# Four fills of probabilities added up by GpSimd before TensorE's product with ones, two loads on another queue, and new orders of all engines, in a two-layer transformer on eight cores

## The chip, the cores and the metric

The kernel runs on all 8 cores of one Trainium2 chip. Each core computes one of eight sequences of 512 tokens of 128 features, with the same weights, and the cores exchange nothing. The metric is the device time in microseconds of the slowest core.

## The reference, cut to what matters

```python
x = x + L0_attn(layernorm(x))      # attention with rotary angles, then h + ffn(layernorm(h))
x = x + L0_moe(layernorm(x))       # 8 experts of 128 -> 256 -> 128, the top two of each token
x = x + L1_attn(layernorm(x))      # attention, plus attention to every 128th key
x = x + L1_experts(layernorm(x))   # 8 experts of 128 -> 128, the top two of each token

def attention(q, k, v):            # 16 heads of 8 features
    mask = (j <= i) & (i - j <= 128)
    scores = where(mask, (q @ k.T) * scale, -inf)
    probs = softmax(scores)        # exp(scores - max) / sum(exp(scores - max))
    return probs @ v
```

The change touches how the sum in that softmax, its denominator, is formed, in both layers.

## The kernel before

**Tiles.** The 512 tokens of a core are four tiles J = 0 to 3 of 128 queries. L is the layer (0 or 1). The window of 128 keys before each query makes a tile J of 1 to 3 look at eight or nine blocks of 32 keys.

**The steps of attention.** For each tile TensorE first computes plain scores in fills of three heads, of which VectorE takes the row maxima (steps `max(L,J,f)` on both engines, lines 618 and 629 and line 1130). ScalarE (`max_high`) and TensorE (`max_rows`, line 638) turn the maxima into four extra rows of the queries. Then TensorE computes the scores again with keys along the partitions, the maxima subtracted (`exp(L,J,i)`, lines 656 and 661): three fills for tile 0, five fills of up to 512 columns for each later tile, in two banks. ScalarE's `exp(L,J,i)` (line 965) writes the exponentials of each fill to one of three buffers of `probs`, so the fourth fill waits until TensorE has read the first. TensorE's `pv(L,J,i)` multiplies a fill by the values (line 680) and by 0/1 columns `head_sum` (line 683), which adds up the probabilities per head: the denominators. Both go to one bank, 4 or 5, and accumulate over the fills. Each later fill has two of four groups of products with the values, and one group of four products with ones. A product of float32 has two records in the trace, so such a group has eight.

**After it.** VectorE takes the reciprocal (`recip`, line 1136) and multiplies (`divide`, line 1141). TensorE projects (`out`, line 703), VectorE adds the residual (line 1149) and takes mean and variance (lines 1153 and 1158), GpSimd computes the inverse root (`rstd_tile`, lines 1351 and 1352), VectorE normalizes (`norm_tile` or `norm`, line 1052), and TensorE turns the tile (`turn_tile` line 708, `turn_half` line 518) for the next stage.

**Orders.** Nothing is scheduled at run time. Each of PE, ACT, DVE and POOL has a written list of steps and runs it strictly in that order; semaphores carry each dependence between engines. A step that waits holds all steps behind it on its engine. The lists are the tables `PE_ORDER`, `ACT_ORDER`, `DVE_ORDER` and `POOL_ORDER`.

**GpSimd's other work.** It multiplies key blocks by a head's mask (`blocks_pool`, line 1374), prepares the first residual (`base`, line 1367), splits the experts' weights into two float16 parts (`split_m1`, lines 1381 to 1383, three instructions of 128x512 for each of four parts; `split_we` alike), adds `h_plus_x` (line 1424), `x2` (line 1429) and the last experts (`joined`, line 1438).

**Loads.** SP starts most loads on its queue. ScalarE's queue carries the identity, the rotary table, `front_q`, then tiles 2 and 3 of the input (the third piece of `xin`) and a float16 identity (`in_identh`). VectorE's `half_stats(0,2)` waits for that third piece; `spread` on TensorE (line 561) waits for `in_identh`.

## Time and profile before

| | us |
|---|---|
| median of 3 runs (136.13 to 136.67) | 136.63 |
| the profiled execution | 135.68 |
| its span on the slowest core, core 1 | 133.9 |
| spans of the eight cores | 132.5 to 133.9 |
| PE busy | 123.2 |
| DVE busy | 102.9 |
| ACT busy | 77.1 |
| POOL busy | 56.4 |

The span reaches from the first to the last instruction of a core; the execution's time has 1.8 us around it. An engine's busy time leaves out waits. The clock granted to TensorE is 0.998 to 1.000 of full speed on all cores.

### The profile page before, as it was taken

Reading aid. Unit: us, or ns where it says so; the run is one execution under the profiler, and the core shown is the slowest. Engines: PE = TensorE matmul, PEld = TensorE weight load, DVE = VectorE, ACT = ScalarE, POOL = GpSimd, SP = SyncE. Lnnn points to the kernel's source line nnn. Section 1 sums busy time; section 2 is a strip of 40 time slices with the busy share of each in tenths; the row PEclk is TensorE's granted clock in tenths of the full one; section 3 lists DMA queues with packets and bytes.
Section 4 is the critical chain, followed back from the end, with each engine's and each line's share of the span. In section 5 each row is a group of like instructions: output and inputs, shape, how many; then the busy total and the mean of one; then the engine's idle time right before and its main releaser. Section 6 shows DMA issues by size and latency. Waiting matters only on the chain.

```text
span 133.9 us, 5362 instructions; the slowest of 8 cores (132.5 to 133.9 us)
## 1 busy us (share of the span) xinstructions
PE 123.2 (92%) x2235; PEld 91.5 (68%) x2235; DVE 102.9 (77%) x305; ACT 77.1 (58%) x182; POOL 56.4 (42%) x116
## 2 busy tenths in 40 slices
PE   7994888899899999999999999889999999999991
PEld 2361564677687986889999896635886978684461
DVE  1248988888683877988989979898898983966793
ACT  0644968988156655443343356937998555562280
POOL 7405405649969980378201300610039932026240
PEclk9999999999999999999999999999999999999999
DMA  4799960000000000000000000000000000000001
GB/s 107 158 209 405 328 219 6 5 10 7 5 5 0 5 0 0 5 0 0 5 0 2 0 0 5 0 5 0 5 5 0 7 5 5 0 7 20 5 0 59
DMA packets 2792, 5.39 MB, mean 40 GB/s; under 512 B 434, under 2 KB 1970, under 8 KB 2508
## 3 DMA queue, kind: packets, MB, share of 16 engines
q1 hardware_dynamic: 2028, 4.56, 11.3%
q10 hardware_dynamic: 740, 0.48, 1.5%
q8 instruction: 18, 0.29, 0.8%
q14 instruction: 6, 0.05, 0.1%
HBM read 4.78 MB, written 0.26 MB: 38 GB/s over the span
## 4 chain that ended last, share of the span: by engine, by line
PE 69%; DVE 13%; DMA 6%; ACT 4%; issue 3%; POOL 2%; ACTq 1%; DVEq 0%
PE banks L788 11%; PE banks L656 7%; PE banks L774 7%; PE banks L680 7%; DMA xin<-x_dram 6%; PE banks L618 6%; PE banks L683 6%; PE banks L661 2%; PE banks L561 2%; PE banks L726 2%; PE banks L719 2%; DVE a L1315 2%; PE banks L720 2%; DVE maxima L1130 2%; PE banks L838 2%
## 5 line engine op out<-in xcount | busy, mean ns | idle before, releaser
L1130 DVE TENSOR_REDUCE maxima<-banks 128x3 f32<-128x480 f32 (+2 forms) x44 | 25.5, 609 | 3.1 <-PE banks L629 2.8
L965 ACT ACTIVATE probs<-banks 128x512 f32<-128x512 f32 (+1 forms) x36 | 20.0, 582 | 9.5 <-PE banks L661 6.0
L1374 POOL TENSOR_SCALAR k_blocks<-k_q_rows,in_small 96x256 f16<-96x256 f16 (+1 forms) x20 | 9.0, 465 | 29.8 <-ACT k_q_rows L876 29.8
L618 PE MATMUL banks<-k_blocks,k_q_rows 96*32 96x480 f16 (+4 forms) x224 | 17.0, 303 | 2.1 <-DVE maxima L1130 1.0
L680 PE MATMUL banks<-probs,v_blocks 128*32 128x32 f32 (+3 forms) x448 | 16.2, 236 | 0.6 <-issue 0.6
L788 PE MATMUL banks<-in_m,moe_hidden 128*128 128x128 f32 x128 | 16.6, 277 | 0.0
L987 ACT ACTIVATE moe_tanh<-banks 128x512 f32<-128x512 f32 x16 | 9.6, 598 | 11.0 <-PE banks L774 10.8
L788 PEld LDWEIGHTS banks<-in_m,moe_hidden 128*128 128x128 f32 x128 | 15.3, 192 | 0.7 <-issue 0.7
L683 PE MATMUL banks<-probs,in_small 128*32 128x128 f32 (+3 forms) x304 | 15.6, 265 | 0.0
L1351 POOL TENSOR_SCALAR ve<-mv 128x1 f32<-128x1 f32 (+1 forms) x17 | 3.3, 196 | 26.8 <-DVE mv L1158 16.2
L876 ACT ACTIVATE k_q_rows<-banks 96x512 f16<-96x512 f32 (+2 forms) x23 | 11.7, 534 | 4.8 <-PE banks L561 3.2
L656 PEld LDWEIGHTS banks<-k_q_rows,k_blocks 100*128 100x128 f16 x224 | 10.9, 98 | 4.0 <-issue 1.3
L656 PE MATMUL banks<-k_q_rows,k_blocks 100*128 100x128 f16 (+3 forms) x224 | 13.5, 199 | 0.2
L774 PE MATMUL banks<-ft_pair,m_pair 128*128 128x256 f16 x96 | 12.6, 273 | 0.4 <-DVE moe_hidden L1249 0.4
L680 PEld LDWEIGHTS banks<-probs,v_blocks 128*32 128x32 f32 x448 | 11.2, 109 | 2.2 <-issue 1.1
L618 PEld LDWEIGHTS banks<-k_blocks,k_q_rows 96*32 96x32 f16 x224 | 7.4, 95 | 7.1 <-issue 4.7
L1249 DVE SCALAR_TENSOR_TENSOR moe_hidden<-moe_tanh,banks 128x512 f32<-128x512 f32 x16 | 10.7, 679 | 0.7 <-ACT moe_tanh L987 0.6
L1352 POOL TENSOR_TENSOR rs<-ve,minus_half 128x1 f32<-128x1 f32 (+1 forms) x17 | 10.5, 619 | 1.4
L629 PE MATMUL banks<-in_masks 128*32 128x192 bf16 (+1 forms) x144 | 10.6, 238 | 0.0
L774 PEld LDWEIGHTS banks<-ft_pair,m_pair 128*128 128x128 f16 x96 | 9.0, 98 | 2.0 <-issue 0.5
L1260 DVE SCALAR_TENSOR_TENSOR acc<-banks,cw,acc 128x128 f32<-128x128 f32 x28 | 8.5, 344 | 1.3 <-PE banks L788 0.9
L683 PEld LDWEIGHTS banks<-probs,in_small 128*32 128x32 f32 x304 | 9.2, 110 | 0.0
(175 smaller groups left out, 267.9 us busy)
## 6 DMA issues: line engine op xcount, KB each, us to landing
in_m<-w_m SPq DMA_DIRECT2D x2, 1024.0 KB, 12.4
in_dense<-w_dense SPq DMA_DIRECT2D x1, 612.0 KB, 8.7
in_we<-w_we SPq DMA_DIRECT2D x1, 512.0 KB, 15.2
in_second<-w_second SPq DMA_DIRECT2D x1, 328.0 KB, 14.9
in_masks<-w_masks SPq DMA_DIRECT2D x1, 272.0 KB, 7.2
out_dram<-a SPq DMA_DIRECT2D x4, 64.0 KB, 1.6
in_front_q<-w_front_q ACTq DMA_DIRECT2D x1, 192.0 KB, 3.9
in_front_k<-w_front_k SPq DMA_DIRECT2D x1, 130.0 KB, 2.8
```

The lines of the kernel that those rows point to most:

```text
L618: pe.matmul(o[:, :, 0:blocks, :], kq[0:PAIR, hg, 1, KB * qb:KB * (qb + 1)], kd[0:PAIR, hg, k0:k0 + blocks, first:first + n, :].rearrange(" ...
L629: mm = pe.matmul(o[:, :, 0:5:4, :], own, mask_q[:, 0:n, :, :], start=False, stop=True, skip_group_check=True)
L656: pe.matmul(b[:, col:col + q], kd[0:ROWS, hg, kb].rearrange("p h k -> p (h k)"), kq[0:ROWS, hg, 1, P * J + q0:P * J + q0 + q], start=(n == ...
L680: pe.matmul(o[KB * hg:KB * (hg + 1), q0:q0 + q], vb[:, kb, hg], p[:, col:col + q], start=(i == 0 and n < HG), stop=False, skip_group_check ...
L683: mm = pe.matmul(o[KB * hg:KB * (hg + 1), P + q0:P + q0 + q], head_sum, p[:, col:col + q], start=False, stop=True, skip_group_check=True)
L774: mm = pe.matmul(pair(2 + u % 2)[:, m], m1p[:, a, at:at + P], fp3[:, b, tok(H)], start=(n == 0), stop=(n == 2))
L788: mm = pe.matmul(bank(u % 2)[:, P * j:P * (j + 1)], hs[:, u % HS, m, P * j:P * (j + 1)], IN["m2"][:, 2 * e + m], start=(m == 0), stop=(m = ...
L876: return act.activation(o, i, ACT.Copy)
L965: act.activation(probs[:, n_fill % 3, 0:n], bank(2 + n_fill % 2)[:, 0:n], ACT.Exp, scale=SCALE).then_inc(s_exp, 1)
L1130: dve.tensor_reduce(mx[:, J, heads[0]:heads[0] + n], bank(n_fill % 2)[:, 0:wide * n].rearrange("p (a b) -> p a b", a=n), AX.X, ALU.max).th ...
L1249: dve.scalar_tensor_tensor(hs[:, u % HS], mth[:, u % 2], 1.0, pair(2 + u % 2), ALU.add, ALU.mult).then_inc(s_hs, 1)
L1352: return pool.tensor_tensor(r[:, tiles], ve[:, n, tiles], minus_half[:, 0:tiles.stop - tiles.start], ALU.pow)
```

## The change

Every fill of a later tile had its own group of products with ones. Now only the fifth fill has it. GpSimd adds up fills 0 to 3 of each later tile in float32, by three new steps `presum(L,J,i)`, i = 1 to 3, each a sum of 128x512, and TensorE multiplies that one sum by the ones behind its fifth fill, after a wait for the third `presum`. Tile 0 is as before. `probs` has six buffers for three. The third piece of `xin` and `in_identh` are started by SP, behind the second piece of `xin`. All four orders are new.

```diff
+NPROBS = 6
+CHAIN = 4
-        probs = sb("probs", [P, 3, 512])
+        probs = sb("probs", [P, NPROBS, 512])
+        psum_t = sb("probs_summed", [P, 2, P * HG])
             sp.dma_start(xin[:, til(1, 0)], x_v[:, til(1, 0)]).then_inc(s_xin[1], 16)
+            sp.dma_start(xin[:, til(2, 0)], x_v[:, til(2, 0)]).then_inc(s_xin[2], 16)
+            load("identh")
             load("small")
...
-            act.dma_start(xin[:, til(2, 0)], x_v[:, til(2, 0)]).then_inc(s_xin[2], 16)
-            act.dma_start(IN["identh"][:], src["identh"]).then_inc(s_in["identh"], 16)
...
             def pv(L, J, i):
...
+                if J and i < CHAIN:
+                    mm.then_inc(s_pv, 1)
+                    return
                 for hg, col, q0, q in SUMS[J][i]:
                     mm = pe.matmul(o[KB * hg:KB * (hg + 1), P + q0:P + q0 + q], head_sum, p[:, col:col + q],
                                    start=False, stop=True, skip_group_check=True)
+                if J and i == len(EXP[J]) - 1:
+                    pe.wait_ge(s_psum, done("presum", L, J, CHAIN - 1))
+                    for hg, col, q0, q in SUMS[J][i]:
+                        mm = pe.matmul(o[KB * hg:KB * (hg + 1), P + q0:P + q0 + q], head_sum, psum_t[:, J % 2, col:col + q],
+                                       start=False, stop=True, skip_group_check=True)
...
             def exp(L, J, i):
-                if n_fill >= 3:
-                    act.wait_ge(s_pv, done("pv", *FILLS[n_fill - 3]))
+                if n_fill >= NPROBS:
+                    before = FILLS[n_fill - NPROBS]
+                    act.wait_ge(s_pv, done("pv", *before))
+                    if before[1] and before[2] < CHAIN:
+                        act.wait_ge(s_psum, done("presum", *before[:2], max(before[2], 1)))
...
+            def presum(L, J, i):
+
+                fill = done("exp", L, J, i) - 1
+                pool.wait_ge(s_exp, fill + 1)
+                if i == 1:
+                    if L or J > 2:
+                        pool.wait_ge(s_pv, done("pv", *((L, J - 2) if J > 2 else (L - 1, J + 2 if J < 2 else 2)), len(EXP[1]) - 1))
+                    first = probs[:, (fill - 1) % NPROBS]
+                else:
+                    pool.wait_ge(s_psum, done("presum", L, J, i - 1))
+                    first = psum_t[:, J % 2]
+                pool.tensor_tensor(psum_t[:, J % 2], first, probs[:, fill % NPROBS], ALU.add).then_inc(s_psum, 1)
```

A line or two of a table, as the other lines are of the same kind:

```diff
-    blocks_pool(0,2,3) split_gates(0) split_gates(1) rstd_tile(1,0) split_m1(0) split_m1(1) rstd_tile(1,1) base(1)
+    split_m1(0) blocks_pool(0,2,3) presum(0,1,1) rstd_tile(1,0) presum(0,1,2) presum(0,1,3) split_m1(1) split_gates(0)
```

**GpSimd, from the key blocks of tiles 2 and 3 in layer 0 to the inverse root of tile 1.** Before:

```order
L1374 TENSOR_SCALAR k_blocks<-k_q_rows,in_small 96x8x32 x4
L1381 TENSOR_SCALAR gate_pairs<-in_dense 128x8
L1382 TENSOR_SCALAR in_dense<-in_dense 128x8
L1383 TENSOR_TENSOR gate_pairs<-in_dense,gate_pairs 128x8
L1381 TENSOR_SCALAR gate_pairs<-in_second 128x8
L1382 TENSOR_SCALAR in_second<-in_second 128x8
L1383 TENSOR_TENSOR gate_pairs<-in_second,gate_pairs 128x8
L1351 TENSOR_SCALAR ve<-mv 128x1
L1352 TENSOR_TENSOR rs<-ve,minus_half 128x1
```

Now, where line numbers are 17 higher (`probs_summed` is the sum of fills):

```order
L1391 TENSOR_SCALAR k_blocks<-k_q_rows,in_small 96x8x32 x4
L1459 TENSOR_TENSOR probs_summed<-probs 128x512
L1368 TENSOR_SCALAR ve<-mv 128x1
L1369 TENSOR_TENSOR rs<-ve,minus_half 128x1
L1459 TENSOR_TENSOR probs_summed<-probs_summed,probs 128x512 x2
L1398 TENSOR_SCALAR m_pair<-in_m 128x512
L1399 TENSOR_SCALAR in_m<-in_m 128x512
L1400 TENSOR_TENSOR m_pair<-in_m,m_pair 128x512
```

The sums of tile 1 stand around the inverse root of tile 0, and a part of the experts' weights has moved ahead of the key blocks.

**GpSimd, the sums of tiles 2 and 3 in layer 0**, up to the inverse root of `rstd(2,0)` (`ve` and `rs` of 128x2) that the turn ahead of the first experts needs:

```order
L1459 TENSOR_TENSOR probs_summed<-probs_summed,probs 128x512
L1441 TENSOR_TENSOR xh<-xin,h 128x128
L1459 TENSOR_TENSOR probs_summed<-probs_summed,probs 128x512
L1459 TENSOR_TENSOR probs_summed<-probs 128x512
L1459 TENSOR_TENSOR probs_summed<-probs_summed,probs 128x512
L1368 TENSOR_SCALAR ve<-mv 128x2
L1369 TENSOR_TENSOR rs<-ve,minus_half 128x2
L1459 TENSOR_TENSOR probs_summed<-probs_summed,probs 128x512
```

Four sums stand ahead of that inverse root here, and the last one of tile 3 right behind it.

**TensorE, the end of tile 3 of layer 0.** Before (L518 is `turn_half(2,0)`, L774 the first expert, L708 `turn_tile(1,2)`):

```order
L680 MATMUL banks<-probs,v_blocks 32x64 x8
L683 MATMUL banks<-probs,in_small 32x128 x4
L680 MATMUL banks<-probs,v_blocks 32x32 x4
L680 MATMUL banks<-probs,v_blocks 32x96 x4
L683 MATMUL banks<-probs,in_small 32x128 x4
L518 MATMUL banks<-in_ident,nrm 128x128 x2
L680 MATMUL banks<-probs,v_blocks 32x128 x4
L683 MATMUL banks<-probs,in_small 32x128 x4
L708 MATMUL banks<-in_ident,nrm 128x128
L774 MATMUL banks<-ft_pair,m_pair 128x256 x6
```

Now:

```order
L688 MATMUL banks<-probs,v_blocks 32x64 x8
L719 MATMUL banks<-in_dense,attended 128x128
L526 MATMUL banks<-in_ident,nrm 128x128 x2
L688 MATMUL banks<-probs,v_blocks 32x32 x4
L688 MATMUL banks<-probs,v_blocks 32x96 x4
L688 MATMUL banks<-probs,v_blocks 32x128 x4
L694 MATMUL banks<-probs,in_small 32x128 x4
L699 MATMUL banks<-probs_summed,in_small 32x128 x4
L790 MATMUL banks<-ft_pair,m_pair 128x256 x6
```

The turn now stands ahead of the last two fills, and the turn of tile 2 behind the first expert.

## Rows read from the trace of the kernel before

**Rows 1.** Windows: stretch, length, busy time of PE, PEld, DVE, ACT, POOL, then clock and DMA

```profile
54.00:85.00 31.00, 30.88 (x263) 27.54 (x261) 27.55 (x91) 14.56 (x32) 10.36 (x22) 1.00 0.01 2
92.00:110.40 18.40, 18.40 (x518) 14.54 (x510) 16.06 (x35) 14.35 (x31) 8.62 (x14) 1.00 0.02 4
124.40:131.90 7.50, 6.47 (x44) 3.96 (x42) 6.92 (x32) 3.43 (x14) 1.81 (x4) 1.00 0.04 11
```

**Rows 2.** Waits: engine and line, who was waited for: us in total, times, longest

```profile
ACT probs L965 <- PE banks L683: 3.2, 4, 1.2
```

**Rows 3.** Timeline of TensorE, tile 2 of layer 0: start, length, engine, line

```profile
38.56 0.39 PE L683 MATMUL banks<-probs,in_small 128*32 128x128 f32 x8
38.78 0.40 PE L680 MATMUL banks<-probs,v_blocks 128*32 128x96 f32 x16
```

**Rows 4.** DMA issues: queue, count, KB each, median us from issue to landing

```profile
xin<-x_dram SPq DMA_DIRECT2D x2, 64.0 KB, 2.8
xin<-x_dram ACTq DMA_DIRECT2D x1, 128.0 KB, 8.0
```

**Rows 5.** Timeline of the start; in brackets the idle time before, and who ended it

```profile
6.47 0.46 PE L534 MATMUL banks<-features,in_front_k 128*128 128x128 f32 x2
6.64 0.34 DVE L1052 TENSOR_SCALAR nrm<-xin,mv,rs 128x128 f32<-128x128 f32 x1 [0.95 <-POOL rs L1352]
7.71 0.69 DVE L1067 TENSOR_TENSOR rope_t<-banks,cos_sin 128x512 f32<-128x512 f32 x1 [0.72 <-PE banks L538]
10.30 0.49 DVE L1039 BATCH_NORM_STATS2 st<-xin 128x6 f32<-128x128 f32 x2 [1.44 <-DMA xin<-x_dram]
10.99 0.39 DVE L1079 TENSOR_TENSOR k_q_pairs<-k_q,k_q_pairs 128x256 f16<-128x256 f32 x1
```

**Rows 6.** Groups by form, GpSimd, two inputs: busy us, mean ns of one, idle before

```profile
L1383 POOL TENSOR_TENSOR m_pair<-in_m,m_pair 128x512 f16<-128x512 f32 x4 | 4.6, 1160 | 0.3
L1424 POOL TENSOR_TENSOR xh<-xin,h 128x128 f32<-128x128 f32 x4 | 1.7, 450 | 0.0
L1429 POOL TENSOR_TENSOR x2b<-acc,in_second 128x256 f32<-128x256 f32 x2 | 1.4, 717 | 0.0
```

**Rows 7.** Timeline of GpSimd, layer 0

```profile
21.26 1.57 POOL L1374 TENSOR_SCALAR k_blocks<-k_q_rows,in_small 96x128 f16<-96x128 f16 x4 [6.37 <-ACT k_q_rows L876]
...
24.01 1.57 POOL L1367 TENSOR_SCALAR a<-xin,mv,rs 128x128 f32<-128x128 f32 x2
28.77 1.83 POOL L1374 TENSOR_SCALAR k_blocks<-k_q_rows,in_small 96x256 f16<-96x256 f16 x4 [3.19 <-ACT k_q_rows L876]
...
31.91 0.19 POOL L1351 TENSOR_SCALAR ve<-mv 128x1 f32<-128x1 f32 x1
32.75 0.62 POOL L1381 TENSOR_SCALAR m_pair<-in_m 128x512 f16<-128x512 f32 x1
...
48.57 0.71 POOL L1352 TENSOR_TENSOR rs<-ve,minus_half 128x2 f32<-128x2 f32 x1
```

**Rows 8.** Timeline of VectorE, a normalization at the time of GpSimd's row at 32.75

```profile
32.80 0.64 DVE L1052 TENSOR_SCALAR nrm<-h,mv,rs 128x128 f32<-128x128 f32 x1 [0.41 <-POOL rs L1352]
39.50 0.35 DVE L1052 TENSOR_SCALAR nrm<-h,mv,rs 128x128 f32<-128x128 f32 x1 [0.42 <-POOL rs L1352]
```

**Rows 9.** Timeline of TensorE, the turn and the first expert

```profile
50.37 0.44 PE L518 MATMUL banks<-in_ident,nrm 128*128 128x128 f32 x2
...
51.47 0.88 PE L774 MATMUL banks<-ft_pair,m_pair 128*128 128x256 f16 x6
```

**Rows 10.** Timeline of VectorE from the last normalization to the end

```profile
124.38 0.34 DVE L1052 TENSOR_SCALAR nrm<-x,mv,rs 128x128 f32<-128x128 f32 x1 [0.74 <-POOL rs L1352]
125.17 0.36 DVE L1227 TENSOR_SCALAR picked<-in_small,top_places 128x8 f32<-128x8 f32 x2
126.69 0.23 DVE L1234 TENSOR_TENSOR picked<-picked 128x8 f32<-128x8 f32 x2
131.55 0.29 DVE L1302 TENSOR_TENSOR a<-a,h 128x128 f32<-128x128 f32 x1
```

More of the change, by code:

```diff
@@ new lines @@
+    pv(1,1,2) max(1,3,2) out(1,0) exp(1,1,4) exp(1,2,0) max(1,3,3) max(1,3,4) exp(1,2,1) exp(1,2,2) pv(1,1,3)
+    pv(1,1,4) pv(1,2,0) pv(1,2,1) turn_tile(4,0) exp(1,2,3) exp(1,2,4) max(1,3,5) out(1,1) pv(1,2,2) max_rows(1,3)
+    pv(1,2,3) pv(1,2,4) exp(1,3,0) gate_bias logits(0) exp(1,3,1) turn_tile(4,1) exp(1,3,2) expert(0,0) exp(1,3,3)
+    exp(1,3,4) logits(1) out(1,2) expert(0,1) pv(1,3,0) pv(1,3,1) pv(1,3,2) pv(1,3,3) pv(1,3,4) turn_tile(4,2)
+    expert(1,0) out(1,3) expert(1,1) expert(2,0) logits(2) turn_tile(4,3) expert(2,1) expert(3,0) logits(3)
```

158 lines of the change are left out of this document (78 added, 80 removed).

## The prediction

> **What bounds the kernel now.** I read the page first (all engines at full clock, TensorE busy for 92% of the span), then the windows by stage, then the waits, and last the timelines of the places that the change moves.
>
> The windows [rows 1] show three kinds of stage. In the experts of layer 0 (54 to 85) and in the attention of layer 1 (92 to 110.4) TensorE is busy to the last tenth, while VectorE has 3.4 and 2.3 us free. TensorE sets the time there. In the last 7.5 us VectorE is busy for 6.92 and TensorE is no longer the bound. At the start a load sets the time: VectorE sits idle for 1.44 us until the third piece of the input lands at 10.3, and the step behind it, at 10.99, is what the first scores wait for [rows 5]. A smaller wait lies in the ring of three buffers: ScalarE's exponentials waited 3.2 us in all for TensorE's products with ones [rows 2].
>
> The execution read here took 135.68 us. My sum is made of differences, so I take them from that execution and apply them to the median, 136.63, which is 0.95 higher.
>
> **Part 1: the products with ones.** One group of four (eight records) starts at 38.56 and the next work at 38.78 [rows 3]: 0.22 us, though each record is shown as 0.39, since records overlap. Each later tile loses three of its five groups: fills 0 to 3 lose theirs, and one for the sum is added. Six later tiles make 18 groups, 18 x 0.22 = 4.0 us, half in each layer. What of it counts depends on what is late next.
>
> **Part 2: GpSimd's additions.** Eighteen of 128x512, float32. The trace of before has no such instruction. From below, one pass with a single input over 512 columns takes 0.62 [rows 7]. A difference of two inputs over 512 columns takes 1.16 [rows 6], and the step from 0.45 at 128 to 0.72 at 256 columns, carried on, gives 0.72 + 2 x 0.27 = 1.25. I take 1.2, between the two rows nearest in kind and size. The upper end is 1.6: VectorE may hold GpSimd as GpSimd holds it (part 3).
>
> In layer 0 these do not fit beside the rest for free. GpSimd has, from the key blocks of tile 1 (start 21.26 before, and 20.3 if the start gains 1.0, part 4), one chain without gaps up to the inverse root that the turn of the first experts needs. In the new order: key blocks 1.6; a base, 1.0 + 1.6; a part of the weights, 0.62 + 0.62 + 1.16 = 2.4; key blocks 1.8; 8 additions, 9.6; two more parts of the weights, 4.8; two inverse roots of one tile at 0.84 (31.91 to 32.75), 1.7; the small weights, three instructions at 0.2, 0.6; two sums of 0.45, 0.9; the inverse root of two tiles, 0.7 + 0.3 = 1.0 [rows 6, 7]. That is 27.0, with 0.3 for gaps, and I allow 0.5 for a wait for tile 1's variance: 20.3 + 27.8 = 48.1. Before, the same root ended at 49.28 [rows 7]. So GpSimd becomes the bound of this stage.
>
> Behind it: VectorE normalizes two tiles, 0.65 and 0.3 more if GpSimd's addition right behind the root holds it (part 3), to 49.1. The turn takes 0.37 and ends at 49.5. Then TensorE has fill 3 (0.22) and fill 4 (0.22, and twice 0.22 for ones) of tile 3, 0.9 us, and the first expert starts at 50.4. Before it started at 51.47 [rows 9]: **1.1 us earlier**, of which the start's 1.0 is a part, not an addition. TensorE alone would have come there at 51.47 - 1.0 - 9 x 0.22 = 48.5, so 1.9 us of its gain are lost to waiting for GpSimd. The turn of tile 2 is moved behind that expert, 0.2 (half of the turn of two tiles), which leaves 0.9.
>
> In the experts nothing changes in amount, and TensorE carries the 0.9 through. One part of the weights moves behind the gates. The seventh expert needs it, at 50.4 + 6 x 31.0 / 16 = 62 [rows 1]. From 48.1 on GpSimd has an addition, two roots, the small weights, the gates' four small steps, two sums and this part ahead of that, 1.2 + 1.7 + 0.6 + 0.8 + 0.9 + 2.4 = 7.6 of 13.9 us, so it is hidden, unless the marks come very late; then it costs what it is late.
>
> In layer 1 GpSimd has room: 8.62 of 18.4 busy [rows 1], and 6 x 1.2 = 7.2 are added there, while two parts of the last weights have moved ahead of it. TensorE is the bound, so the groups count in full: tiles 1 and 2, 6 x 0.22 = **1.3**; tile 3, 3 x 0.22 = **0.7**. The third addition of tile 3 is hidden: behind the fourth fill TensorE has another fill, a projection, an expert and four products with values, some 3 us, against 0.6 for the exponential and 1.2 for the addition.
>
> **Part 3: who waits for whom anew.** TensorE's fifth fill waits for GpSimd's third addition, and behind it in TensorE's order stands all the rest; that wait is in the chain above. ScalarE's ring of six takes away its 3.2 us of waits, but ScalarE is no bound, so I cost it at nothing. The price of GpSimd beside VectorE is in one pair of rows [rows 7, 8]: the normalization at 32.80 took 0.64 while GpSimd's pass ran from 32.75 to 33.37, and the same one at 39.50 took 0.35. It ended 0.07 after GpSimd's pass. I take 0.3, the measured excess, for the normalization at the turn. Its bounds are nothing and, if an addition holds it to its end, 0.9. The Trainium skill, SBUF — State Buffer, section "SBUF: two separate sides", has it as an exclusive lock held for the whole instruction, the other engine blocked. This row agrees as far as it goes, and by that rule the first expert would start 0.6 later; the rest of what it would do is a rival below.
>
> **Part 4: the start.** ScalarE started the third piece at 10.3 - 8.0 = 2.3, and its 128 KB took 8.0 us; the two pieces of 64 KB on SP's queue took 2.8 at the median [rows 4]. SP will start it at about the same time, and twice the bytes at twice the 2.8 land near 7.9. VectorE then takes its moments in the 0.5 us that it has before the rotation. But TensorE's first projection now stands behind the second turn, which waits for the normalization ending at 6.98. Before, projection to rotation took 7.71 - 6.47 = 1.24 [rows 5]. Now it starts at 7.15, the rotation at 8.4, 0.7 later than before, and the step that was held until 10.99 comes 2.3 after the start of the rotation less the wait, at 10.0 (rotation, sum, ScalarE's rounding, each as before). Gain **1.0**, bounds: nothing below 10.3 for the load, see rivals. The mask of keys has to wait for a base on GpSimd now, until some 11.2, and is needed at 11.5, so it is hidden by 0.3.
>
> **Part 5: the end.** VectorE is filled from its last normalization (124.38) to 131.84 [rows 10]. The new order puts six small instructions behind that normalization that stood ahead of it: two marks (0.36), two sums (0.23) [rows 10], a maximum and a gate at the mean 6.92 / 32 = 0.22 each [rows 1]: **1.0 us back**. They leave idle time ahead of the normalization, where VectorE waited anyway.
>
> **Sum.** 0.9 + 1.3 + 0.7 - 1.0 = 1.9. So 136.63 - 1.9 = **134.7** (a profiled execution near 133.8).
>
> **Rivals.**
> TensorE's gain in full: GpSimd's chain is not as tight as I laid it, since steps ahead of it come earlier. The junction gains 1.0 + 2.0 - 0.2 = 2.8 instead of 0.9, and the sum is 3.8: 132.8. For it: TensorE had waits of its own there. Against: every link of GpSimd's chain has a row. Chance 0.20.
> VectorE held to the end of each addition: 0.6 at the turn, and up to 0.9 at three other normalizations that stand right before an addition (tile 0 of layer 0, tiles 0 and 1 of layer 1). Half of the latter, with the 2.3 us that VectorE has free: 0.9 more. The sum falls to 0.4: 136.2. By the rule of the Trainium skill on the lock (the same page and section) this is the case. Chance 0.14.
> **Slower:** the addition is dear. Eight stand ahead of the root of the turn, each 0.1 above 1.2 puts the experts back by 0.8, and above 1.44 (8 x 0.24 = 1.9) the change loses. At 1.6 it is 134.7 + 3.2 = 137.9. For it: GpSimd's rows were taken when VectorE was not always busy. Against: a mean of 1160 ns over four at four different times [rows 6]. Chance 0.12.
> The third piece lands late after all, near 10.3: its moments now stand ahead of the rotation, so the first scores come 1.4 later than before instead of 1.0 sooner. 134.7 + 2.4 = 137.1. Chance 0.06.
> The change does not free TensorE: the products with ones ran in the shadow of other waits. Then only the start is left, and the end takes it back: 136.6. Against it rows 3, where work follows every 0.22 us. Chance 0.06.
> My forecast keeps 0.42.
>
> **How the numbers follow.** About 0.5% (0.7 us) can be told from no change here. Faster by more than that (below 135.95) are the forecast but for 0.02, the first rival, and 0.05 of the second: 0.65, and I add 0.05 from a mild case of dear additions. Within 0.5%: 0.14, from the second and fifth rivals. Slower: 0.16. The range goes from the first rival's 132.8, a little beyond it to 132.6, to 136.8, which takes in the second and the fifth and leaves out most of the dear additions and the late load.
>
> **What would show it.** An addition of 1.16 to 1.25 us; GpSimd busy without a gap from 20 to 48 us; the turn ahead of the first expert waiting for VectorE behind GpSimd's root, with TensorE idle for over a microsecond; the first expert at 50.4. The first scores 1.0 sooner, the third piece landed before 8. In the last tile no wait of TensorE for GpSimd. From VectorE's last normalization to its last sum 8.5 us instead of 7.5. Wrong would be: TensorE without idle time before the first expert (then the first rival), normalizations of over 1.0 us (the second), additions above 1.4 (the third).

## The result: slower by 2.1%

| | before | after |
|---|---|---|
| median, us | 136.44 | 139.55 |
| lowest and highest of its 4 runs | 136.13, 136.67 | 138.70, 142.27 |
| the profiled execution | 135.68 | 138.73 |
| spans of the eight cores | 132.5 to 133.9 | 134.8 to 136.9 |
| POOL busy, slowest core | 56.4 | 79.5 |

The ratio is 1.021, interval 1.012 to 1.030. Runs in a slower state of the chip, such as that of 142.27 us (one die long, at a lower clock), are in no ratio, and e5 and e7 below have too few others for one. The prediction said 134.7, faster: wrong in sign. The cores of after, with their span and mean granted clock:

```profile
core 0: 136.6 us, clock 0.999
core 1: 134.9 us, clock 0.998
core 2: 136.9 us, clock 0.999
core 3: 135.0 us, clock 1.000
core 4: 134.8 us, clock 1.000
core 5: 136.7 us, clock 1.000
core 6: 136.6 us, clock 0.988
core 7: 136.7 us, clock 0.999
```

They fall in two groups, near 135 and near 136.7. So there are two questions: why the better group is 2 us slower than before, and what the other five lose besides. The page of the slowest core: the engines' busy time, and the first lines of the chain that ended last.

```profile
PE 123.4 (90%) x2091; PEld 90.2 (66%) x2091; DVE 105.5 (77%) x305; ACT 76.4 (56%) x182; POOL 79.5 (58%) x134
...
PE 51%; DVE 17%; POOL 14%; ACT 9%; issue 7%; POOLq 0%; ACTq 0%; DVEq 0%
```

**The junction before the first experts.** Timelines of GpSimd, VectorE and TensorE on core 1 of after (start, duration, engine, line, names; in brackets the idle time and what ended it):

```profile
46.24 1.27 POOL L1459 TENSOR_TENSOR probs_summed<-probs_summed,probs 128x512 f32<-128x512 f32 x1
47.60 0.19 POOL L1368 TENSOR_SCALAR ve<-mv 128x2 f32<-128x2 f32 x1
47.88 0.71 POOL L1369 TENSOR_TENSOR rs<-ve,minus_half 128x2 f32<-128x2 f32 x1
48.55 1.26 POOL L1459 TENSOR_TENSOR probs_summed<-probs_summed,probs 128x512 f32<-128x512 f32 x1
...
46.33 0.25 DVE L1064 BATCH_NORM_AGGREGATE mv<-st 128x2 f32<-128x6 f32 x2
...
48.62 1.53 DVE L1069 TENSOR_SCALAR nrm<-x,mv,rs 128x128 f32<-128x128 f32 x2 [0.87 <-POOL rs L1369]
50.07 0.28 DVE L1166 TENSOR_TENSOR h<-banks,a 128x128 f32<-128x128 f32 x1
...
47.89 0.46 PE L719 MATMUL banks<-in_dense,attended 128*128 128x128 f32 x2
50.30 0.41 PE L526 MATMUL banks<-in_ident,nrm 128*128 128x128 f32 x2 [1.94 <-DVE nrm L1069]
```

The data of the inverse root is there at 46.6, GpSimd comes to it at 47.60, and its chain from 19.89 to 48.59 has no gap over 0.4. Then the next addition starts, and the normalization of two tiles, 0.60 when nothing is beside it, takes 1.53 and ends with it. TensorE waits 1.94 us. In before there is no wait over 0.95 behind 30 us on any core.

**The start.** TensorE on core 1 and then on core 2 of after:

```profile
4.83 0.60 PE L508 MATMUL banks<-in_rope 24*128 24x512 bf16 x2 [0.25 <-DMA in_rope<-w_rope]
5.36 0.82 PE L874 MATMUL banks<-zeros 128*128 128x512 f16 x3
...
7.07 0.39 PE L542 MATMUL banks<-features,in_front_k 128*128 128x128 f32 x2
7.30 0.39 PE L543 MATMUL banks<-features,in_front_k 128*128 128x128 f32 x2
```

```profile
4.50 1.03 PE L508 MATMUL banks<-in_rope 24*128 24x512 bf16 x2
5.46 1.46 PE L874 MATMUL banks<-zeros 128*128 128x512 f16 x3
...
7.83 0.72 PE L542 MATMUL banks<-features,in_front_k 128*128 128x128 f32 x2
8.34 0.63 PE L543 MATMUL banks<-features,in_front_k 128*128 128x128 f32 x2
...
10.41 0.39 PE L542 MATMUL banks<-features,in_front_k 128*128 128x128 f32 x2
```

The same three products with zeros take 0.82 or 1.46: 2.4 or 1.2 GHz. On cores 0, 2, 5 and 7 TensorE stays at 1.2 GHz until about 10 us, and VectorE's first maximum comes at 14.0 to 14.3 instead of 12.4 to 12.8. The column of the granted clock says 1.00 in that stretch; only durations tell. (The trace has no record of the clock for cores 0, 2 and 7 before 10.1 to 10.3 us, and none at all for core 5.) The fifth slow core, 6, has clock 0.988: it fell to 1.2 GHz at 51.5 us, behind the wait at the turn.

**The same milestones on cores with the same start** (us; first maxima at 12.44 and 12.45; from the timelines):

| | before, core 3 | after, core 1 | difference |
|---|---|---|---|
| feed-forward starts | 39.21 | 39.48 | +0.3 |
| turn (2,0) | 48.80 | 50.30 | +1.5 |
| first expert | 49.90 | 51.66 | +1.8 |
| turn (3,1) | 86.80 | 88.79 | +2.0 |
| last normalization | 123.37 | 124.37 | +1.0 |
| last addition | 130.55 | 132.05 | +1.5 |

So the loss is at the junction; layer 1 wins 1.0 back and the tail gives 0.5 away. Core 1 of before, on which the prediction rests, began its maxima at 13.71 since its third piece landed late [rows 5]; the seven others began at 12.4 to 13.2.

### The profile page after: what moved, and what is told of

It reads as the page before. It is cut to its first block, busy times and chain, and to the rows that moved or that the text cites. A ratio compares the mean times of both kernels' runs of the same rounds, so it can differ in the third digit from the quotient of the medians.

```text
span 136.9 us, 5105 instructions; the slowest of 8 cores (134.8 to 136.9 us)
## 1 busy us (share of the span) xinstructions
PE 123.4 (90%) x2091; PEld 90.2 (66%) x2091; DVE 105.5 (77%) x305; ACT 76.4 (56%) x182; POOL 79.5 (58%) x134
## 4 chain that ended last, share of the span: by engine, by line
PE 51%; DVE 17%; POOL 14%; ACT 9%; issue 7%; POOLq 0%; ACTq 0%; DVEq 0%
POOL probs_summed L1459 9%; PE banks L804 8%; PE banks L790 5%; PE banks L874 5%; DVE maxima L1147 5%; PE banks L626 3%; PE banks L664 3%; PE banks L569 2%; ACT k_q_rows L890 2%; PE banks L688 2%; POOL rs L1369 2%; DVE nrm L1069 2%; ACT probs L982 2%; DVE acc L1277 2%; PE banks L865 1%
## 5 line engine op out<-in xcount | busy, mean ns | idle before, releaser
L1459 POOL TENSOR_TENSOR probs_summed<-probs_summed,probs 128x512 f32<-128x512 f32 x12 | 15.3, 1274 | 2.7 <-ACT probs L982 1.8
L1368 POOL TENSOR_SCALAR ve<-mv 128x1 f32<-128x1 f32 (+1 forms) x17 | 3.3, 193 | 18.0 <-DVE mv L1064 12.2
L688 PE MATMUL banks<-probs,v_blocks 128*32 128x128 f32 (+3 forms) x448 | 13.0, 236 | 0.1
L790 PE MATMUL banks<-ft_pair,m_pair 128*128 128x256 f16 x96 | 12.1, 273 | 0.0
L626 PEld LDWEIGHTS banks<-k_blocks,k_q_rows 96*32 96x32 f16 x224 | 6.6, 95 | 6.9 <-issue 3.6
L688 PEld LDWEIGHTS banks<-probs,v_blocks 128*32 128x32 f32 x448 | 9.4, 110 | 2.1 <-issue 1.0
L637 PE MATMUL banks<-in_masks 128*32 128x192 bf16 (+1 forms) x144 | 10.3, 238 | 0.0
L874 PE MATMUL banks<-zeros 128*128 128x512 f16 x23 | 9.1, 528 | 1.0 <-DVE zeros L1045 1.0
## 6 DMA issues: line engine op xcount, KB each, us to landing
in_second<-w_second SPq DMA_DIRECT2D x1, 328.0 KB, 12.8
```

Source lines behind the costliest of these rows:

```text
L626: pe.matmul(o[:, :, 0:blocks, :], kq[0:PAIR, hg, 1, KB * qb:KB * (qb + 1)], kd[0:PAIR, hg, k0:k0 + blocks, first:first + n, :].rearrange(" ...
L688: mm = pe.matmul(o[KB * hg:KB * (hg + 1), q0:q0 + q], vb[:, kb, hg], p[:, col:col + q], start=(i == 0 and n < HG), stop=False, skip_group_ ...
L790: mm = pe.matmul(pair(2 + u % 2)[:, m], m1p[:, a, at:at + P], fp3[:, b, tok(H)], start=(n == 0), stop=(n == 2))
L874: pe.matmul(bank(1 if n < 6 else 2).rearrange("p (a n) -> p a n", a=4), zeros[:], zeros[:].unsqueeze(1).broadcast_to([P, 4, P]), start=Tru ...
L1459: pool.tensor_tensor(psum_t[:, J % 2], first, probs[:, fill % NPROBS], ALU.add).then_inc(s_psum, 1)
```

## Experiments

"Falls" are cores whose granted clock is 0.50 in some stretch behind 30 us while TensorE works; waits are TensorE's waits for another engine of over 1.0 us (a wait of 0.8 to 1.03 for a sum at 33 to 36 us, in the runs with additions in layer 0, is left out: no core fell behind it); "late" are cores with a first maximum after 13.5. All from the profiled execution. Ratios are to the kernel before, with 95% intervals. To compare cores whatever their start, I also take the time from the first maximum to the end of the span: 120.2 us in before, as a mean of its eight cores, and 122.4 to 122.7 on the seven cores of after without a fall.

| run | ratio | waits | falls behind them | late |
|---|---|---|---|---|
| before | | none | 0 | 1 |
| after | 1.021 [1.012, 1.030] | 1.93 turn; 1.10 tail | 1; 0 | 4 |
| e1 | 1.025 [1.021, 1.029] | 1.92; 1.10 | 4; 1 | 0 |
| e2 | 1.039 [1.034, 1.043] | 1.00, 1.56; 1.10 | 6; 0 | 6 |
| e3 | 1.063 [1.060, 1.067] | 2.48 and 1.36; 1.10 | 8; 6 | 0 |
| e4 | 1.026 [1.021, 1.031] | 1.10 | 1 | 5 |
| e5 | profile alone | 1.10 | 1 | 3 |
| e6 | 1.049 [1.043, 1.055] | 1.94 (at 74; 1.37 behind it on two cores); 1.10 | 5; 6 | 0 |
| e7 | profile alone | 1.94 (at 74); 1.44 (and 1.72 on two cores) | 7; 8 | 1 |
| e8 | 0.996 [0.992, 1.000] | none | 0 | 1 |
| e9 | 1.011 [1.008, 1.014] | 1.10 | 3 | 2 |
| e10 | 1.018 [1.014, 1.022] | 1.10 | 1 | 1 |
| e11 | 1.020 [1.015, 1.024] | 2.10 | 6 | 4 |
| e12 | 1.007 [1.003, 1.011] | 1.10 | 3 | 0 |
| e13 | **0.994 [0.990, 0.997]** | none | 0 | 0 |
| e14 | 1.007 [1.002, 1.011] | 1.23 | 5 | 1 |
| e15 | 1.001 [0.998, 1.005] | none | 0 | 2 |
| e16 | 0.996 [0.992, 1.000] | none | 0 | 1 |
| e17 | 1.009 [1.005, 1.013] | none | 0 | 4 |

### The start: e1, e17, e8

e1 is the changed kernel with

```diff
-    warm(0) rope_table(0) rope_table(1) warm(1) turn_half(0,0) warm(2) turn_half(0,1) project(0,0) warm(3)
+    warm(0) rope_table(0) warm(1) turn_half(0,0) rope_table(1) warm(2) project(0,0) turn_half(0,1) warm(3)
-    begin rope_copy(0) rope_copy(1) features(0,0) features(0,1) high_kq(0) rows_act(0,0,0) rows_act(0,0,2)
+    begin features(0,0) rope_copy(0) features(0,1) high_kq(0) rope_copy(1) rows_act(0,0,0) rows_act(0,0,2)
```

> The changed kernel, with TensorE's and ScalarE's first steps in the order of the kernel before (second angle product behind the first turn, first projection ahead of the second turn); the loads stay where the change put them. Theory (the new start leaves TensorE at 1.2 GHz until 10.4 us on five of eight cores): in this run all eight cores rise before 6.5 us, the first maximum is at 12.4 to 12.9 on every core instead of up to 14.3, the slowest core's span falls from 136.9 to about 135.2, and the ratio to the kernel before is about 1.009. Rival (the split of the cores comes from the chip or from the third load on the other queue, not from the order): the spans still fall in two groups 1.7 us apart, ratio 1.02 as now.

No core started late, as the theory said, but the ratio did not move, which it had not foreseen: cores without a fall spanned 134.5 to 134.8, and five others fell to 1.2 GHz later. Windows of 2 us (span, then busy time of PE, PEld, DVE, ACT and POOL, then the granted clock) of core 6, which fell, and under them two lines of its timeline and the same two of core 0, which did not fall:

```profile
48.00:50.00 2.00, 0.46 (x5) 0.27 (x2) 1.29 (x2) 0.50 (x2) 1.90 (x2) 0.97 0.00 0
50.00:52.00 2.00, 1.61 (x30) 1.28 (x34) 1.41 (x6) 0.38 (x1) 0.85 (x3) 0.50 0.00 0
52.00:54.00 2.00, 2.00 (x33) 1.41 (x26) 1.30 (x3) 0.08 (x1) 0.85 (x4) 0.67 0.00 0
```

```profile
50.39 0.66 PE L526 MATMUL banks<-in_ident,nrm 128*128 128x128 f32 x2 [1.93 <-DVE nrm L1069]
50.97 1.08 PE L688 MATMUL banks<-probs,v_blocks 128*32 128x32 f32 x24
```

```profile
50.09 0.41 PE L526 MATMUL banks<-in_ident,nrm 128*128 128x128 f32 x2 [1.92 <-DVE nrm L1069]
50.43 0.65 PE L688 MATMUL banks<-probs,v_blocks 128*32 128x32 f32 x24
```

Both waited equally long. From its first maximum to its end core 6 took 123.6 us, core 0 122.4. Over all eight cores it was 122.4 to 122.6 for the three without a fall and 123.6 to 124.2 for the five with one: a fall costs 1.2 to 1.7 us. e17 puts the same two lines, the other way round, into the kernel before, alone:

> The kernel before with the first steps of TensorE and ScalarE in the change's order (both angle products directly behind the first eight products with zeros, first projection behind the second turn), loads and all else as before. Theory (in that order TensorE stays at 1.2 GHz until about 10 us on about half of the cores, in 15 of the 24 cores of the three profiles that had it and in none of the eight of before): first maximum at 13.6 or later on 3 to 7 of 8 cores, those cores' spans 134.2 to 135.0, nothing else moved, ratio 1.006 to 1.012. Rival (the late starts come from the loads on SP's queue, which all three had): first maxima as before, ratio 0.998 to 1.002.

Four cores were late, with the loads as before: **the new start alone costs 0.9%, 1.2 us.** It moves the angle products and the first projection at once, and no run parts the two. Counted over the profiles, late starts came on 19 of 32 cores with the change's start (after, e2, e4, e17) and on 17 of 120 with the old one. e8 is the kernel before with

```diff
-            act.dma_start(xin[:, til(2, 0)], x_v[:, til(2, 0)]).then_inc(s_xin[2], 16)
-            act.dma_start(IN["identh"][:], src["identh"]).then_inc(s_in["identh"], 16)
+            sp.dma_start(xin[:, til(2, 0)], x_v[:, til(2, 0)]).then_inc(s_xin[2], 16)
+            load("identh")
```

> The kernel before with the third piece of x and the small fp16 identity loaded on SP's queue instead of ScalarE's, nothing else. Theory (only one core of the profiled run of before had the piece late; the queue costs and gives nothing on the others): first maxima at 12.1 to 13.2 on all cores, ratio 0.997 to 1.001. Rival (what stands behind on SP's queue, the small constants and masks, now lands late): first maxima later than 13.2 on most cores, ratio above 1.004.

Seven first maxima lie at 12.2 to 13.1, the eighth core was late (14.5). The loads are worth 0 to 0.8%, if anything. Keep this run in mind for e13: it has none of the additions and none of the new orders.

### The junction: e2, e4, e10, e5, e11

e2 moves one step of GpSimd:

```diff
-    presum(0,3,2) rstd(2,0) presum(0,3,3) rstd_tile(1,2) split_gates(1) h_plus_x(2) rstd_tile(1,3) gates(0)
+    presum(0,3,2) rstd(2,0) rstd_tile(1,2) presum(0,3,3) split_gates(1) h_plus_x(2) rstd_tile(1,3) gates(0)
```

> The changed kernel with one step of GpSimd moved: the last addition of tile 3 in layer 0 stands behind the inverse root of the feed-forward norm (1,2) and no longer directly behind that of the half (2,0), beside whose normalization on VectorE it ran. Theory (a GpSimd addition holds VectorE's normalization until it ends: 1.27 us instead of 0.34): the two normalizations take 0.35 each, the turn comes 0.9 us earlier against the first exponentials, slowest span about 136.0, ratio about 1.013. Rival (the long normalization has another cause, or TensorE only waits elsewhere, since the sum then comes a step later): ratio 1.02 as now, and a wait of TensorE for the sum in tile 3.

Timelines of e2's core 1, VectorE, GpSimd and TensorE:

```profile
48.64 0.60 DVE L1069 TENSOR_SCALAR nrm<-x,mv,rs 128x128 f32<-128x128 f32 x2 [0.85 <-POOL rs L1369]
...
50.92 1.27 DVE L1069 TENSOR_SCALAR nrm<-h,mv,rs 128x128 f32<-128x128 f32 x1 [0.24 <-POOL rs L1369]
...
50.85 1.26 POOL L1459 TENSOR_TENSOR probs_summed<-probs_summed,probs 128x512 f32<-128x512 f32 x1
...
49.39 0.41 PE L526 MATMUL banks<-in_ident,nrm 128*128 128x128 f32 x2 [0.99 <-DVE nrm L1069]
...
52.16 0.66 PE L699 MATMUL banks<-probs_summed,in_small 128*32 128x128 f32 x8 [1.56 <-POOL probs_summed L1459]
```

The hold is shown: the first normalization is back at 0.60 and TensorE's wait shrank by 0.95; the addition now holds the next normalization (1.27) instead. But the time got worse, as the rival said: the addition waits behind a root, TensorE waits 1.56 for the sum, and six cores fell.

e4 leaves layer 0's nine additions out, and TensorE makes those products with ones itself (`ADDED` names the tiles that GpSimd sums):

```diff
+ADDED = ((1, 1), (1, 2), (1, 3))
-                if J and i < CHAIN:
+                if (L, J) in ADDED and i < CHAIN:
```

> The changed kernel in its own orders, but the additions of layer 0 are left out of GpSimd and TensorE makes those nine groups of products with ones itself, as before (9 x 0.22 = 2.0 us of TensorE). Theory (GpSimd bounds the end of layer 0's attention: nine additions of 1.35 us in an unbroken chain of 28.7 us, then a held normalization): the inverse root (2,0) comes at its data, no idle of TensorE over 0.5 us before the turn, and although TensorE has 2.0 us more to do the first expert is 0 to 1 us earlier than in the changed kernel; ratio 1.010 to 1.018, the split of the cores at the start as now. Rival (TensorE is the bound in layer 0 and the additions are hidden): 1.5 to 2 us slower than the changed kernel, ratio 1.033.

The root comes at its data and the wait at the turn is gone, as the theory said. The ratio, 1.026, lies above its 1.018 and can't be told from the changed kernel's: of TensorE's 2.0 us in layer 0 nothing reached the time. Its cores without a fall took no more from first maximum to end than those of after (121.7 to 122.4 for 122.4 to 122.7). e10 takes out only tile 3's three additions and has the old start:

> The changed kernel with before's start of TensorE and ScalarE (as e1), and the additions of tile 3 of layer 0 left out of GpSimd: TensorE makes its three groups of products with ones (0.66 us) itself. Tiles 1 and 2 of layer 0 and all of layer 1 keep theirs. Theory (GpSimd's chain bounds the turn, and its three last additions, 4.0 us, are what makes it late; the fall to 1.2 GHz follows the wait): GpSimd is ahead of the inverse root's data again, the normalization takes 0.60 for both tiles instead of 1.5, TensorE waits under 1.2 us before the turn, the turn comes 0.8 to 1.3 us sooner than in e1, no core falls at 50 us, ratio 1.008 to 1.015 against e1's 1.025. Rival (the wait is in the data, not in GpSimd): the turn comes where it did, ratio 1.025 or more.

On core 0 the turn came at 48.71 without a wait (e1, core 0: 50.09), the normalization took 0.60, no core fell there. The ratio, 1.018, is below e1's 1.025, though the intervals overlap a little, and above the expected 1.015. Even so the first expert, 50.05, is no earlier than in before (49.90), though TensorE does 1.3 us less in layer 0: the change's order there, with a wait of 1.02 us for tile 1's sum at 33.6, costs what six groups give.

e5 is e1 with eight products with zeros ahead of the turn:

```diff
-    exp(0,3,3) exp(0,3,4) pv(0,3,2) out(0,2) turn_half(2,0) pv(0,3,3) pv(0,3,4) moe_up(0,0) route_logits(0)
+    exp(0,3,3) exp(0,3,4) pv(0,3,2) out(0,2) warm(7) turn_half(2,0) pv(0,3,3) pv(0,3,4) moe_up(0,0) route_logits(0)
...
+                if n == 7:
+                    pe.wait_ge(s_mt, done("max_rows", 0, NJ - 1))
```

> The changed kernel with TensorE's and ScalarE's start as before (as in e1) and, ahead of the turn of half (2,0) in layer 0, eight products with zeros (0.22 us each, 1.7 us in all) into the free bank 7, in the 1.93 us in which TensorE waited there for GpSimd's inverse root. They compute nothing that is used. Theory (that idle of 1.93 us itself costs the same as before, but TensorE falls to 1.2 GHz behind it on some cores, four of eight in e1, and loses 1.7 us more there): no core falls near 50 us, all spans but those that fall in the tail are 134.4 to 135.2, ratio 1.010 to 1.015 against 1.025 of e1. Rival (the falls to 1.2 GHz have nothing to do with the wait): as many cores fall at 50 us as in e1, ratio 1.025.

No core fell at 50 us. On core 0 the turn came at 50.52, 37.89 behind the first maximum (12.63), on core 0 of e1 37.76 behind it, so the filling cost 0.1. The profile bears the theory out as to the falls, in one execution: seven cores took 122.3 to 122.9 from first maximum to end, and the eighth, which fell in the tail, 124.3. That execution took 140.45 us all the same, more than e1's median of 139.5, since three cores started late, and one of them is the one that fell (span 138.6). So that filling the wait makes the kernel faster is not shown. e11 is the converse, on the kernel before:

```diff
+                for k in range(2 if (n, H) == (2, 0) else 0):
+                    pool.tensor_tensor(spare[:, k], IN["m1"][:, 0:480], IN["m1"][:, 512:992], ALU.add)
```

> The kernel before with two more additions of GpSimd (128x480 each, some 1.2 us, into a buffer that nothing reads) between the data and the inverse root of half (2,0), so that TensorE waits before the turn as it does in the changed kernel; nothing else is changed. Theory (a wait of about 2 us costs its own length and, on about half of the cores, 1.7 us more, since TensorE falls to 1.2 GHz behind it): wait of 1.7 to 2.4 us at 49 us on all cores, 3 to 6 of the 8 cores fall to 1.2 GHz there, their spans 136.5 to 137.5, the others 134.8 to 135.5; ratio 1.022 to 1.03. Rival (the falls come from what the change computes, not from the wait): no core falls, ratio 1.013 to 1.018.

```profile
51.39 0.41 PE L519 MATMUL banks<-in_ident,nrm 128*128 128x128 f32 x2 [2.10 <-DVE nrm L1053]
51.73 0.43 PE L681 MATMUL banks<-probs,v_blocks 128*32 128x128 f32 x8
```

```profile
51.93 0.63 PE L519 MATMUL banks<-in_ident,nrm 128*128 128x128 f32 x2 [2.09 <-DVE nrm L1053]
52.49 0.66 PE L681 MATMUL banks<-probs,v_blocks 128*32 128x128 f32 x8
```

Cores 4 and 6 of e11, both with the same wait: one goes on at 2.4 GHz, the other, like five more, at 1.2. The ratio of 1.020 (expected 1.022 to 1.030) is as large as the whole loss of the change, from a wait of 2.1 us alone. From first maximum to end the two cores without a fall took 121.7 and 121.9, the six with one 122.8 to 123.7, before 120.2: the wait itself costs 1.6 us and the fall behind it 1.0 to 1.9 more.

### Layer 1 and the tail: e3, e6, e7, e9, e12 to e16

e3 was meant to have the old layer 0 and the change's layer 1:

> The orders of the kernel before until the end of layer 0, without any addition there; layer 1 and the tail in the orders of the change, with its nine additions on GpSimd. The third load stays on SP's queue. Theory (the additions pay in layer 1, 1.0 us, of which the new tail gives back 0.5; the loss lies in the start, 1.8, and in layer 0, 1.9): ratio 0.995 to 1.000, spans all within 1 us of each other. Rival (TensorE's relief in layer 1 is worth nothing, what was gained there was the recovery of slack from layer 0's delay): ratio 1.003 to 1.010.

Both theories failed. I had left GpSimd's splits of the last weights behind the key blocks, at 100.8, ahead of the additions; TensorE waited 2.48 us for a sum, and all eight cores fell, seven of them for 6.8 to 6.9 us and one for 3.4. e6 moved the splits ahead:

> As e3 (orders of the kernel before to the end of layer 0, no addition there; layer 1 and tail in the change's orders with their nine additions), but with GpSimd's two splits of the last experts' weights in front of layer 1's attention, where the change has them, instead of among its additions. Theory (the additions pay in layer 1, the loss is made in the start, in layer 0's end and its order; from core 3 of before and core 3 of the changed kernel: 26.9 us from the projection's turn (3,0) of before kept, 1.0 gained by the last normalization, 0.5 given back in the tail): no TensorE idle over 0.8 us before 120 us, slowest span 132.5 to 133.3, ratio 0.994 to 1.000. Rival (the change's layer 1 only recovered slack): ratio 1.003 to 1.010.

Another wait, again mine: `rstd(3,0)` stood ahead of `gates(1)` on GpSimd, while VectorE's old order wants the gates first; 1.94 us at 74, 1.049. e7 is e6 with the old tail:

> As e6, with the tail (from the last product of attention on, VectorE from the first pick, ScalarE from the first weighed copy) in the order of the kernel before. Theory (the change's tail has TensorE wait 1.10 us for ScalarE's weighed copies, which stand behind the last two gate functions, and that is the 0.5 that the tail gives back): the wait before the last tile's first expert product is under 0.4 us, the time from the last normalization to the last addition is 7.2 instead of 7.7, and the ratio is 0.003 to 0.004 below e6's: 0.990 to 0.996. Rival (the six small instructions of VectorE cost as much when they stand ahead of the last normalization, now that it comes sooner): the same as e6.

The old order of VectorE has tile 1's gates ahead of tile 3's reciprocal. Here the denominators come sooner, and TensorE waited 1.44 us for what stands behind them; all eight cores fell, two of them behind a further wait of 1.72. From last normalization to last addition it was 7.17 on the six others, as in before and as the theory had it. e9 is e6 with those two steps in the old order:

```diff
-    h_plus_x(2) h_plus_x(3) rstd(2,1) rstd(3,0) gates(1) x2(0) split_we(0) split_we(1) blocks_pool(1,0,3) rstd(3,1)
+    h_plus_x(2) h_plus_x(3) rstd(2,1) gates(1) rstd(3,0) x2(0) split_we(0) split_we(1) blocks_pool(1,0,3) rstd(3,1)
```

> As e6, with one step of GpSimd put back where the kernel before has it: the gates of the second half of experts ahead of the inverse root (3,0). In e6 they stood behind it and TensorE waited 1.94 us at 74 us for the experts' scaling. Theory (the additions pay in layer 1 where GpSimd has nothing else to do): no wait of TensorE over 0.8 us before 120 us, no core falls to 1.2 GHz before the tail, first expert at 49.9 like before, the last normalization 0.6 to 1.0 us sooner than in before, spans 132.5 to 133.3 (134.5 where a core falls in the tail), ratio 0.997 to 1.005. Rival (the nine additions are worth nothing in layer 1): ratio 1.008 to 1.015.

1.011: the wait and the falls that went with it were worth 0.038. It is above the theory's range and within the rival's, which e15 refutes below. Timelines of e9's core 2, VectorE and GpSimd, and behind them of e12's:

```profile
74.10 1.31 DVE L1069 TENSOR_SCALAR nrm<-acc,mv,rs 128x128 f32<-128x128 f32 x2
...
74.02 0.73 POOL L1446 TENSOR_TENSOR x2b<-acc,in_second 128x256 f32<-128x256 f32 x1
74.71 0.62 POOL L1398 TENSOR_SCALAR we_pair<-in_we 128x512 f16<-128x512 f32 x1
```

```profile
73.61 0.59 DVE L1069 TENSOR_SCALAR nrm<-acc,mv,rs 128x128 f32<-128x128 f32 x2
...
74.38 0.72 POOL L1448 TENSOR_TENSOR x2b<-acc,in_second 128x256 f32<-128x256 f32 x1 [0.81 <-DVE nrm L1069]
```

e12 lets GpSimd wait for that normalization:

```diff
+                if H == 0:
+                    pool.wait_ge(s_norm, done("norm", 3, 0))
```

> As e9, with one wait more on GpSimd: the sum of the residual and the bias, and with it the two splits of expert weights behind it, begins only when VectorE's normalization (3,0) is done. In e9 that normalization took 1.31 us beside them, against 0.60 in the kernel before. Theory (GpSimd's passes hold it): it takes 0.60, TensorE's wait of 0.83 us before the turn (3,0) falls to under 0.3, everything behind comes 0.5 to 0.7 us sooner, ratio 1.006 to 1.009 against e9's 1.011. Rival (it waits for the late root or for its place in the queue): no difference, 1.011.

0.59 for 1.31, the wait at the turn (3,0) gone. The ratio, 1.007, is as expected, though its interval overlaps e9's.

e13 puts ScalarE's copies `weighed(1,4..7)` ahead of `gate_exp(1,3)`:

```diff
-    features_tile(1,2) gate_exp(1,1) features_tile(1,3) gate_exp(1,2) gate_exp(1,3) weighed(1,4) weighed(1,6)
-    weighed(1,5) weighed(1,7) weighed(2,0) weighed(2,1) weighed(2,2) weighed(2,3) weighed(2,4) weighed(2,5)
+    features_tile(1,2) gate_exp(1,1) features_tile(1,3) gate_exp(1,2) weighed(1,4) weighed(1,6) weighed(1,5)
+    weighed(1,7) gate_exp(1,3) weighed(2,0) weighed(2,1) weighed(2,2) weighed(2,3) weighed(2,4) weighed(2,5)
```

> As e12, with ScalarE's four weighed copies of tile 1 ahead of the gate function of tile 3 instead of behind it. Theory A (ScalarE's order sets the tail's 0.5 us and the wait): TensorE's wait of 1.10 us before the last tile's last expert product is gone (under 0.3), no core falls to 1.2 GHz in the tail, last normalization to last addition 7.2 instead of 7.7, ratio 0.998 to 1.003. Theory B (VectorE's last maximum, 0.6 us behind its logits, sets the end and TensorE's wait is beside the path): the wait and the falls go, which is worth 0.6 to 1.0 us of the slowest core, but the time from the last normalization to the last addition stays at 7.6 to 7.7, ratio 1.001 to 1.006. Rival to both (the falls there do not come from the wait): ratio as e12's.

The last tile's last expert product on TensorE, which waits for these copies, on core 2 of e12 and of e13:

```profile
126.82 0.28 PE L850 MATMUL banks<-be_pair,ones 2*128 2x256 f16 x1 [1.10 <-ACT moe_tanh L1014]
```

```profile
126.88 0.28 PE L850 MATMUL banks<-be_pair,ones 2*128 2x256 f16 x1
```

No wait over 1 us, no falls, **0.994: faster than both kernels**, if by 0.6% only, and better than either theory had it. The tail from last normalization to last addition stayed at 7.65, so it is not ScalarE's order that sets it (theory B). e14 took VectorE's last maximum ahead:

> As e13, and on VectorE the last tile's maximum of the logits and what follows it ahead of two of tile 1's weighed sums, which then fill the gaps between the small dependent steps. Theory B: the maximum comes 0.3 to 0.5 us sooner, last normalization to last addition 7.2 to 7.3 us, ratio 0.003 under e13's, 0.997 to 1.002, so the nine additions of layer 1 pay about nothing to 0.3 per cent. Theory A: nothing more than e13.

The tail became 7.17, theory B's value, but tile 1's sums now came late for TensorE (a wait of 1.23), five cores fell, and 1.007 is worse than e13. e16 tried a middle way (tile 1's sums, then the maximum, then tile 2's gates):

> e13 with VectorE's last maximum ahead of three small steps of tile 2's gates, but behind tile 1's weighed sums, whose banks TensorE waits for. Theory: TensorE waits under 0.4 us before the last tile's expert products, no core falls in the tail, last normalization to last addition 7.3 to 7.5 us against 7.65, ratio 0.991 to 0.993. Rival (ScalarE's eight weighed copies of tile 2, whose gates now come later, set the end instead): the same as e13 or 0.2 us more.

Tail 7.92, ratio 0.996: the rival. e15 is e13 without any addition:

> e13 without any addition: TensorE makes the products with ones for every fill of both layers, as in the kernel before; orders, loads and six buffers of probabilities as in e13. Theory (TensorE bounds the attention of layer 1, and the nine groups of products, 2.0 us, are worth about 1 us there): the last normalization 0.8 to 1.5 us later than in e13, measured from the turn (3,1): ratio 1.001 to 1.006. Rival (the additions are worth nothing, the gain is all order, loads and the lost waits): ratio as e13's, 0.992 to 0.997.

From turn (3,1) to the last normalization it takes 36.6 to 37.0 us, e13 35.6 to 36.4, before 36.0 to 36.6. e15 is at 1.001, e13 at 0.994, the intervals apart: **in these orders the nine additions of layer 1 are worth 0.8%, 1.0 us.** Late starts are not the reason, though e15's profile has two and e13's none: from first maximum to end it is 121.1 in e15 and 120.05 in e13, as means of eight cores.

But e8, with before's orders and no addition, is at 0.996 and took 120.0 from first maximum to end, as e13 did. Up to the last normalization e13 is 0.4 us ahead of it (35.8 from turn (3,1), e8 36.2), and its tail gives that back (7.65 for 7.17). So the additions repay what the new orders of layer 1 and the tail cost, and **no run shows that they make the kernel faster than the moved loads alone do.**

## Why the prediction was wrong

**Part 1** (18 groups of 0.22) holds as an amount: behind the first maximum TensorE is busy for 112.9 us in e15 and 110.9 in e13, 2.0 for nine groups. Between before and after it fell by 2.0 and not by 4.0 (112.4 to 110.4); the new orders add busy time (e15, with all of before's products, has 112.9), and I have not traced the rest. Its worth does not hold: in layer 1 I let 2.0 us count in full, and e13 against e15 shows 1.0; in layer 0 it was nothing (e4).

**Part 2.** The addition took 1.27 (18 of them), and 1.41 to 1.46 from one start to the next where the next needs its sum, 1.23 to 1.36 elsewhere, for my 1.2. The eight of the chain came to 10.5 for 9.6, 0.9 more, as much as the chain grew: 28.7 us for 27.8. The root ended at 48.59 for 48.1. The mechanism (GpSimd bounds the junction) was right, its size off by 0.5. The first expert came at 51.66 for 50.4: 0.5 for the root, 0.6 for the held normalization (part 3). What failed first is the step behind it, "Before it started at 51.47 [rows 9]: 1.1 us earlier": 51.47 belongs to core 1, whose start was late. The other cores of before had their first expert at 49.9 to 50.5. Against them my own 50.4 was no gain at all, and 51.66 is 1.2 to 1.8 later. A slowest core is a reference for a change only in what made it slowest. Nor did I ask what else fills TensorE while it waits: before, groups of products stood ahead of the turn; the new order puts two fills behind it.

**Part 3.** I took 0.3 for the held normalization; it was 0.93, my upper bound. The rival "VectorE held to the end of each addition" has the right mechanism, in two places for certain (1.27 for the first of the two tiles at 48.6, and 1.07 at 31.3) and beside e9's passes. That is what the Trainium skill, SBUF — State Buffer, section "SBUF: two separate sides", says of an exclusive lock; the trace agrees for this normalization, SBUF to SBUF. VectorE's reciprocal beside an addition (0.92 at 46.50) was not longer than elsewhere. Of the three other normalizations that the rival named, only that of tile 0 in layer 0 was held (the 1.07); the two of layer 1 took 0.35, since the additions began 0.16 and 1.5 us after them.

**Part 4.** The third piece landed before 8, as forecast. But its 1.0 us was there for core 1 only, and the new order of the first steps had a price that I did not look for: the first maximum is late on 19 of 32 cores, on 14 of them with TensorE's rise to 2.4 GHz some 4 us later (e17: 1.2 us).

**Part 5.** 7.17 became 7.68: 0.5 for my 1.0. The six instructions are there, and the term is mis-sized by half. What counts among them is the last maximum and what follows it: taken ahead, the tail is 7.17 again (e14).

**Missing altogether** was the price of a wait beyond its length. I saw that TensorE would idle for over a microsecond and booked it as gain not realized. Behind waits of 1.9 to 2.1 us TensorE fell to 1.2 GHz on 23 of 40 cores (after, e1, e6, e7, e11), and a fall costs 1.2 to 1.7 us (e1); in each of these five profiles at least one of the eight cores has one. The Trainium skill, TensorE: Matmul & The Clock Gate, section "Why this matters for your kernels", warns of idle gaps between bursts of products, but of longer ones than any of these waits. Here the measurement decides: waits of 1.1 to 2.1 us already count, with falls behind them on 50 of 128 cores.

The parts against the measured 2.1%: wait and falls at the junction up to 2.0% (e11), start 0.9% (e17), loads 0 to -0.8% (e8), layer 1 -0.8% (e15), tail 0.5 us. They don't add up, since the time is that of the slowest core: in after a late start and a fall gave nearly the same span (136.6 to 136.9 and 136.6), and e1, without late starts, had falls on five cores and the same time. Not settled: why e13 gains more than either theory said, since it takes away a wait and the falls behind it at once; which of the two moved steps makes the start late; and what decides which cores start late with the old order.

## What to carry to other kernels

When work moves from a full engine to a spare one, follow the spare engine's chain up to the next point where all meet: eight additions of 1.3 us used up all the slack there, and layer 0 gained nothing, while layer 1, where GpSimd had room, gained half of TensorE's relief, and its new orders took that back. Look in the new profile for every wait of TensorE over 1 us and remove it by order before judging the idea (filling it, as e5 did, kept the clock in one profile, but no time shows a gain): e9 to e13 are one idea at 1.011 and at 0.994. Compare cores with the same start, not the slowest with the slowest. And compare the mended kernel with each of its parts alone: e13 is no faster than e8, its two moved loads.
